# Second self attention: two of four score banks shifted and summed on VectorE, exponentials of 512 on ScalarE

## The diff under test

For the second self attention alone (`split`), banks 2 and 3 go another way. After both maxima VectorE adds the negated maxima to the 1024 scores of these banks and writes `shifted` in SBUF. ScalarE takes the exponentials of these banks in two instructions of 4 heads x 128, with no bias and no row sums. VectorE adds up these eight rows of `prob` in two reduces ahead of the reciprocal. The next scores wait for the subtraction and for the first two groups of exponentials, not for all four.

```diff
+        split = not causal
+        if split:
+            shifted = sb("shifted", [P, 2, 4, P])
...
                 def scores(b):
-                    pe.wait_ge(p_ready, count(PG * b))
+                    if split:
+                        pe.wait_ge(shift_ready, b)
+                        pe.wait_ge(p_ready, count(PG * (b - 1) + 2))
+                    else:
+                        pe.wait_ge(p_ready, count(PG * b))
...
                 def exps(b, u, i):
                     c, r = i % 2, 2 * (i // 2)
+                    if split and r:
+                        act.wait_ge(shift_ready, b + 1)
+                        act.wait_ge(pT_done, count(PG * (b - 1) + i + 1))
+                        j = 4 * GROUPS[i]
+                        nc.scalar.activation(prob[:, j:j + 4, :].rearrange("p (r e) s -> p r e s", e=2), shifted[:, :, 2 * c:2 * c + 2, :],
+                                             ACT.Exp).then_inc(p_ready, 1)
+                        return
...
                 def row_max(b):
...
+                    if split:
+                        dve.wait_ge(max_ready, 2 * b + 2)
+                        dve.wait_ge(p_ready, count(PG * b))
+                        nc.vector.tensor_tensor(shifted.rearrange("p r e s -> p (r e) s"), ps_s[:, 2:4].rearrange("p r e s -> p (r e) s"),
+                                                bcast(nmax[:, 2:4].rearrange("p r e -> p (r e)"), P), ALU.add).then_inc(shift_ready, 1)
 
                 def reciprocals(b, u):
                     dve.wait_ge(p_ready, PG * b + PG)
+                    if split:
+                        for i in (2, 3):
+                            j = 4 * GROUPS[i]
+                            m = nc.vector.tensor_reduce(sums[u][:, j:j + 4], prob[:, j:j + 4, :], AX.X, ALU.add)
+                        m.then_inc(half_sums, 1)
+                        dve.wait_ge(half_sums, b + 1)
                     dve.wait_ge(spread_ready, b)
                     nc.vector.reciprocal(rec[:], sums[u][:]).then_inc(rec_ready, 1)
```

More of the change, by code:

```diff
@@ L309, in attention_stage @@
         s_done, max_ready, p_ready = sem("s_done"), sem("max_ready"), sem("p_ready")
+        shift_ready, half_sums = sem("shift_ready"), sem("half_sums")
         pT_done, pT_in, pv_done, o_ready = sem("pT_done"), sem("pT_in"), sem("pv_done"), sem("o_ready")
```

## What the kernel has to compute

```python
q = (x @ Wq.T).reshape(B, T, h, dh).transpose(0, 2, 1, 3)   # B=16, T=128, h=16, dh=16
k = (x @ Wk.T).reshape(B, T, h, dh).transpose(0, 2, 1, 3)
v = (x @ Wv.T).reshape(B, T, h, dh).transpose(0, 2, 1, 3)
att = jnp.einsum('bhqd,bhkd->bhqk', q, k) / jnp.sqrt(jnp.float32(dh))
p = jax.nn.softmax(att, axis=-1)
out = jnp.einsum('bhqk,bhkd->bhqd', p, v)
out = out.transpose(0, 2, 1, 3).reshape(B, T, D)
return out @ Wo.T            # then x = layernorm(x + this)
```

## The kernel as it stood

| what | value |
|---|---|
| profiled execution, time | 2231.06 us |
| its span | 2229.3 us |
| last exponential of the second self attention starts | 981.6 us |
| busy in 820 to 880 us (60 us): PE / DVE / ACT / POOL | 49.74 / 29.42 / 48.50 / 5.82 us |
| granted TensorE clock in 820 to 880 us | 1.00 |
| scores of two blocks in a row start at (L399, PE) | 850.52, 861.47 us |
| eight exponentials, first start to the start of what follows | 865.82 to 868.58 us |
| X written (L623), end | 863.09 + 0.41 us |

### Profiler output for the unedited kernel

How to read it: one execution, slowest core, us unless ns; L and a number is a source line. 1 busy time by engine, 2 the same in 40 slices (tenths; PEclk the granted TensorE clock), 3 DMA queues, 4 the chain that set the end, 5 groups by cost and what they waited for, 6 DMA issues and landing times. The chain is left out here.

```text
span 2229.3 us, 29925 instructions
## 1 busy us (share of the span) xinstructions
PE 1698.8 (76%) x8262; PEld 1120.6 (50%) x8262; DVE 1287.9 (58%) x2797; ACT 899.1 (40%) x2804; POOL 701.1 (31%) x672
## 2 busy tenths in 40 slices
PE   5666768445445558878999899899889779799975
PEld 3544533243222246645565555565555556577753
DVE  3888769858766545546556666656666432223245
ACT  3555510132233148755444445444444412233311
POOL 0223256202343611114333433333333127100075
PEclk9899879656666879989999999999999969899988
DMA  3111700010111200020000000000010052333232
GB/s 97 36 35 35 298 29 0 0 35 15 38 57 52 85 22 12 12 107 8 6 8 5 7 5 5 5 5 7 7 45 0 0 183 105 96 103 104 93 102 85
DMA packets 68344, 108.51 MB, mean 49 GB/s; under 512 B 9820, under 2 KB 55516, under 8 KB 67548
## 3 DMA queue, kind: packets, MB, share of 16 engines
q1 hardware_dynamic: 58563, 83.26, 11.1%
q0 software_dynamic: 8704, 23.08, 3.3%
q10 hardware_dynamic: 1008, 1.31, 0.2%
HBM read 60.04 MB, written 41.29 MB: 45 GB/s over the span
## 5 line engine op out<-in xcount | busy, mean ns | idle before, releaser
L1631 ACT ACTIVATE x_prob<-x_s,x_nb,x_rs 128x256 f32<-128x256 f32 x256 | 142.4, 560 | 270.2 <-DVE x_nb L1722 270.1
L503 ACT ACTIVATE a_prob<-a_ps_s,a_nmax 128x128 f32<-128x128 f32 x512 | 180.8, 392 | 0.8 <-DVE a_nmax L593 0.8
L1776 POOL TENSOR_TENSOR x_qr<-x_own,x_other 128x512 f32<-128x512 f32 x64 | 81.1, 1268 | 265.2 <-DVE x_other L1681 265.2
L1541 PE MATMUL x_s<-x_kT,x_qT 128*128 128x256 f32 x512 | 145.1, 410 | 0.0
L2218 POOL DMA_INDIRECT m_got<-moe_out,m_slot_u x64 | 61.9, 968 | 238.6 <-DMA moe_out<-m_ysb 211.1
L1552 PE MATMUL x_p<-ident,x_prob 128*128 128x128 f32 x512 | 83.5, 288 | 69.1 <-DVE x_prob L1730 69.1
L1489 PE MATMUL x_F<-w_x_wq,x_xT 128*128 128x512 f32 x256 | 131.9, 641 | 0.3 <-ACT x_kT L1622 0.3
L1559 PE MATMUL x_o<-x_pT,x_v 128*128 128x512 f32 x256 | 124.1, 608 | 6.2 <-ACT x_pT L1639 6.2
L1552 PEld LDWEIGHTS x_p<-ident,x_prob 128*128 128x128 f32 x512 | 63.2, 147 | 120.3 <-DVE x_prob L1730 86.2
L503 ACT ACTIVATION_READ_ACCUMULATOR a_prob<-a_ps_s,a_nmax 128x1 f32 x512 | 118.6, 232 | 0.0
L1726 DVE RECIPROCAL x_rsum<-x_sums 128x2 f32<-128x2 f32 x128 | 21.2, 166 | 167.4 <-ACT x_prob L1631 167.4
(11 more groups left out here) (322 smaller groups left out, 4123.6 us busy)
## 6 DMA issues: line engine op xcount, KB each, us to landing
moe_in<-zero SPq DMA_DIRECT2D x20, 512.0 KB, 14.3
m_xs<-moe_in SPq DMA_DIRECT2D x79, 128.0 KB, 2.1
moe_out<-m_ysb SPq DMA_DIRECT2D x79, 128.0 KB, 1.7
a_wv<-in_L_ffn_mxw SPq DMA_DIRECT2D x12, 512.0 KB, 3.5
w_ex_gu<-in_L_ffn_expert_gu SPq DMA_DIRECT2D x1, 5632.0 KB
mx_out<-mx_ysb SPq DMA_DIRECT2D x10, 512.0 KB, 3.0
a_xs<-X SPq DMA_DIRECT2D x32, 128.0 KB, 2.9
w_ex_down<-in_L_ffn_expert_down SPq DMA_DIRECT2D x1, 2816.0 KB
```

The costliest lines, as they stand in the source:

```text
L503: m = nc.scalar.activation(prob[:, h, :], ps_s[:, bank, at, :], ACT.Exp, bias=nmax[:, bank, at:at + 1], accum_out=sums[u][:, h:h + 1])
L1541: m = nc.tensor.matmul(ps_s[i % 2][:, e, :], qT[u][:, h // REP, h % REP, :], kT[u][:, h // REP].rearrange("p t s -> p (t s)"), start=True, ...
L1631: m = nc.scalar.activation(prob[i % 2][:, e, :], ps_s[i % 2][:, e, :], ACT.Exp, bias=nb[:, h:h + 1], scale=rs[u][:, h:h + 1], accum_out=su ...
```

## Timing with the edit

The kernel needs nearly the same time, 0.46% more.

The changed kernel takes 2240.0 us (median of five runs, 2238.37 to 2240.99); the kernel before, run beside it, 2229.0 us (five runs). The ratio is 1.0046, 95% interval 1.0035 to 1.0058: slower, by 11 us.

A forecast was written before the change was run, and what follows sets the result against it. ScalarE paced the 10.94 us block; after the change VectorE's loop would, at 10.2 + 1.4 = 11.6 us. About 0.6 us in some 15 blocks loses 9 us, the last block returns about 1: 2239 us, range 2233 to 2246.

The forecast's parts named there:

- VectorE's loop: Second self attention: reciprocal, maxima, first eight exponentials, a_qT, a_kM, a_oT, a_res, statistics, reciprocal again; about 10.2 us alone, 11.6 after.
- the gain of ScalarE would turn into waiting for the maxima: Second self attention: ScalarE, relieved of about 1.6 us a block, waits for the maximum as VectorE's loop becomes 11.6 us.
- only 0.8 us of slack: VectorE's loop, second self attention: first maximum done at 865.02, exponentials at 865.82, its one slack 0.8 us.
- 1.4 was estimated: Two row sums before the reciprocal: 1.15 to 1.35 us plus about 0.15 us wait, 1.4 us added to VectorE's loop.
- The size of the operations: New VectorE operations: subtraction about 1.2 us, two sums 1.15 to 1.35 us, from a 0.68 us reduce and half a maximum, 0.57.
- the subtraction costs nothing: VectorE's subtraction over 1024 elements, about 1.2 us, falls between the maxima and a_kM, which waits for a_qT anyway.
- ScalarE's relief is about 1.6 us a block: Second self attention: eight exponentials of 128, 2.76 us, become two of 512 at 0.59 us each.
- about 0.6 us in each of some 15 blocks, 9 us: Second self attention: the block grows from 10.94 to 11.6 us, so the stage loses 9 us.
- 0.15 us was added for a wait: VectorE's loop: about 0.15 us for the wait that orders the two sums before the reciprocal.
- the last block gives back about 1 us: Last block of the second self attention: its shorter exponentials give back about 1 us.
- The way to the other side: Sums at half the estimate or in VectorE's waits for a_ps_o, a_rstd: loop about 10.6 us, kernel near 2226; faster 0.11.

## Looking back

### Why the prediction was right, and where its sum was off

**The main cause: the two row sums stand on VectorE's loop, in front of the next maxima.** The changed kernel took 2240.0 us against 2229.0. The same instructions, with the sums moved to where VectorE waits for the output matmuls anyway, took 2219.55 us (before, beside it: 2230.22). Leaving the sums out gave 2217.58 us. The prediction, 2239 us with a range of 2233 to 2246, named this loop and said that the gain of ScalarE would turn into waiting for the maxima.

**That VectorE's loop had only 0.8 us of slack: right.** By the slack is meant the time between the first maxima of a block and ScalarE's exponentials, which need them. The two sums push the reciprocal, and with it the next maxima, back by 1.24 us; 1.4 was estimated. Less the 0.80 us of slack, and with 0.05 us from the maxima to the exponentials, that makes 0.49 us, and blocks at full clock went from 10.94 to 11.43 us; the prediction said 11.6 us and 0.6 more. Over the whole program ScalarE, which had waited 0.8 us in all for the maxima of the self attentions, then waited 11.9 us: its relief turned into waiting.

The size of the operations had come from neighbours: 0.68 us for a reduce of 512, which is what the sums measured (678 ns), and about 1.2 us for the subtraction (1225 ns). The Trainium skill, "VectorE: DVE Perf Modes", section on the fixed extra latency of SBUF-source operations, gives (N+151)/0.96 ns for an addition of two fp32 tensors, under a heading on sources in SBUF; for 1024 elements that is an estimate of 1224 ns. This trace agrees with 1225 ns, though one of the operands is in PSUM here.

**That the subtraction costs nothing: right.** VectorE still waited 0.89 us for the queries after it. With the subtraction left out that wait was 2.24 us, and the thirteen blocks between the first output and the fourteenth took 155.09 us against 154.83.

**That ScalarE's relief is about 1.6 us a block: slightly too large.** The exponentials of 512 took 694 ns where 590 was assumed, and a pair 1.15 to 1.23 us from first start to last end, against 2.76 us for eight of 128: 1.5 to 1.6 us. In the blocks of the changed kernel it was off the path.

**The step that was mis-sized is the loss of "about 0.6 us in each of some 15 blocks, 9 us" from the loop alone.** With TensorE kept at full clock by three matmuls a block whose result nothing reads, these thirteen blocks lost 150.13 - 143.72 = 6.4 us, 0.49 us each, and the stage as a whole 186.01 - 181.11 = 4.9 us. Three things made the 0.6 too large: VectorE's loop was taken as 10.2 us where 10.94 - 0.8 gives 10.14; 0.15 us was added for a wait behind the sums, and the trace shows 0.03 us from their end (864.81) to the reciprocal; and VectorE had waited 0.20 us in front of the reciprocal before, where it now waits 0.13, which took up part of the sums. The other half was not in the prediction at all: TensorE, waiting up to 2.18 us for VectorE instead of 0.66, was granted a lower clock in part of the blocks (0.94 on average instead of 1.00). The output matmuls, which are on the same loop, then took up to 2.08 us instead of 1.13 (at a granted clock of 0.50), and such blocks 11.8 to 12.7 us. With the clock held, the stage took 5.3 us less. The total came out near because the term left out made up for the one that was too large, so the total is no evidence for the sum.

**That the last block gives back about 1 us: wrong place.** The end of the stage, behind the fourteenth output, took 1.1 us longer. What came back, 1.95 us, came at the start, before the first output, where VectorE has no output and no layer norm to do.

**The way to the other side was real.** The prediction said that with the sums in VectorE's waits for the output the block would fall to about 10.6 us and the kernel to 2226 us. With the sums moved behind the copy of the values, where VectorE waits for the output, blocks took 10.26 and about 10.63 us and the kernel 2219.55 us. In the changed program the sums are written in front of the reciprocal, and the trace shows VectorE taking them in that order, behind its wait.

### What to carry to other kernels

When work goes from a busy engine to one with idle time, look at its place in the second engine's order before its amount: find the loop that runs through that engine, and put the work where it waits for others, not behind its wait and ahead of what others wait for. Here the place of the same 1.3 us a block was worth 20 us in the kernel, from 11 us slower to 11 us faster, while leaving the work out altogether gained only 2 us more. And look at what a longer wait does to TensorE: if the next matmuls are on the path and start at a lower clock, the wait is paid twice.

### What the runs showed that was not expected

- A wait of TensorE that grew from 0.66 to about 2.15 us lowered its granted clock in some blocks and not in others: at 882.81 the output took 2.07 us after a wait of 2.15 us, at 906.92 it took 1.13 us after a wait of 2.13 us. In a stage that repeats with the same pattern, six of fourteen outputs were slow, down to a granted clock of 0.50. Three matmuls whose result nothing reads, 1.56 us in each wait, brought the clock back to 1.00. Why one such wait lowers it and the next does not stays open.
- Blocks come in pairs of different length in every kernel, before too (10.95 and 11.20 us, after 11.43 and 11.74). In every second block of the kernel after, VectorE is idle for about 0.46 us after X (the layer norm's result) where it is otherwise idle for about 0.13. The program's loop holds two blocks; that its turn is the reason is argued, not tested.
- Each of the added matmuls on fp32 operands shows as two in the trace (three as six, six as twelve); three of 256 columns took 1.56 us at full clock.
